# The last three attentions written out in pairs, and two small products of TensorE at another place in its step

**Profiler page.** How to read it: one execution, slowest core, us unless ns; L and a number is a source line. 1 busy time by engine, 2 the same in 40 slices (tenths; PEclk the granted TensorE clock), 3 DMA queues, 4 the chain that set the end, 5 groups by cost and what they waited for, 6 DMA issues and landing times.

```text
span 775.4 us, 12750 instructions
## 1 busy us (share of the span) xinstructions
PE 563.2 (73%) x2710; PEld 367.9 (47%) x2757; DVE 670.4 (86%) x2670; ACT 561.6 (72%) x679; POOL 453.2 (58%) x397
## 2 busy tenths in 40 slices
PE   0586578777787778777777777877778777877775
PEld 0572235444454444455445444545445444445544
DVE  8835899989989988998999998999899898899875
ACT  1799987777777876777776876778777787677610
POOL 3002576666665766667666576667665776666661
PEclk9989788878887887887887887887888788788876
DMA  8987999999999999999999999999999999999820
GB/s 327 412 305 292 417 411 411 413 416 415 414 413 415 416 416 413 414 415 416 415 414 414 419 412 416 415 414 416 415 414 414 415 415 416 414 415 415 331 56 20
DMA packets 53315, 299.09 MB, mean 386 GB/s; under 512 B 11071, under 2 KB 12735, under 8 KB 20530
## 3 DMA queue, kind: packets, MB, share of 16 engines
q1 hardware_dynamic: 41010, 281.36, 88.6%
q0 software_dynamic: 12288, 17.55, 6.4%
HBM read 298.78 MB, written 8.52 MB: 396 GB/s over the span
## 4 chain that ended last, share of the span: by engine, by line
PE 33%; DMA 31%; DVE 13%; ACT 11%; issue 9%; POOL 1%; DVEq 1%; ACTq 0%; SPq 0%; POOLq 0%
DMA adj_ring<-in_adj_dram 31%; PE words L1211 13%; PE summed L1248 8%; ACT edge L544 5%; PE words L1200 4%; DVE edge L749 3%; ACT edge L550 3%; DVE work L933 3%; PE small L1233 2%; PE summed L1245 2%; PE summed L1249 2%; DVE work L867 1%; DVE share_more L921 1%; PE words L1173 1%; DVE work L937 1%
## 5 line engine op out<-in xcount | busy, mean ns | idle before, releaser
L496 POOL DMA_INDIRECT near_all<-table,index x320 | 369.8, 1156 | 161.2 <-issue 161.2
L1211 PE MATMUL words<-edge,eye_bits 128*128 128x512 bf16 x978 | 265.5, 410 | 10.4 <-ACT edge L550 5.7
L544 ACT ACTIVATE edge<-adj_ring 128x2048 bf16<-128x2048 f32 x128 | 243.7, 1905 | 6.6 <-DMA adj_ring<-in_adj_dram 5.4
L550 ACT ACTIVATE edge<-edge 128x2048 bf16<-128x2048 bf16 x128 | 244.4, 1910 | 4.0
L1211 PEld LDWEIGHTS words<-edge,eye_bits 128*128 128x128 bf16 x1024 | 102.7, 114 | 147.7 <-issue 64.9
L749 DVE TENSOR_SCALAR edge<-adj_ring 128x2048 bf16<-128x2048 f32 x128 | 158.0, 1235 | 8.6 <-DMA adj_ring<-in_adj_dram 8.6
L502 POOL DMA_INDIRECT near_all<-table,index x64 | 76.5, 1196 | 143.9 <-issue 109.2
L1233 PE MATMUL small<-child_more,work 128*128 128x44 f32 x128 | 29.9, 327 | 152.1 <-DVE work L867 152.1
L1248 PE MATMUL summed<-work,eye 128*128 128x128 f32 x640 | 127.9, 373 | 1.2 <-DVE work L937 1.2
L1248 PEld LDWEIGHTS summed<-work,eye 128*128 128x128 f32 x640 | 118.3, 279 | 1.4 <-DVE work L937 1.4
L1233 PEld LDWEIGHTS small<-child_more,work 128*128 128x128 f32 x128 | 23.3, 228 | 156.5 <-DVE child_more L861 156.5
(11 more groups left out here) (103 smaller groups left out, 765.8 us busy)
## 6 DMA issues: line engine op xcount, KB each, us to landing
adj_ring<-in_adj_dram SPq DMA_DIRECT2D x256, 1024.0 KB, 18.7
near_all<-table,index POOLq DMA_INDIRECT x384, 5.6
table<-near_all SPq DMA_DIRECT2D x4, 1056.0 KB, 5.2
x_all<-in_x_dram SPq DMA_DIRECT2D x4, 1024.0 KB, 10.2
out_dram<-x_all SPq DMA_DIRECT2D x3, 1024.0 KB, 17.9
out_dram<-x_all SPq DMA_DIRECT2D x1, 512.0 KB, 23.3
out_dram<-x_all SPq DMA_DIRECT2D x1, 256.0 KB, 2.0
out_dram<-x_all SPq DMA_DIRECT2D x4, 64.0 KB, 1.6
```

Of the source, the lines that this page charges most:

```text
L496: pool.indirect_dma_start(near[k][:, s, :], None, table, bass.IndirectOffsetOnAxis(ap=index[k][:, s:s + 1].bitcast(U32), axis=0), bounds_c ...
L544: nc.scalar.activation(edge[b][:, q * CHUNK:(q + 1) * CHUNK], adj_ring[:, b * CHUNKS + q, :], ACT.Sign) \
L550: nc.scalar.activation(edge[b][:, q * CHUNK:(q + 1) * CHUNK], edge[b][:, q * CHUNK:(q + 1) * CHUNK], ACT.Relu).then_inc(edges_by_scalar, 1)
L1211: done = nc.tensor.matmul(words[b][:, h * BANK:(h + 1) * BANK], eye_bits[:, c, :], edge[b][:, at:at + BANK], start=False, stop=(c == BITS ...
```

**Timings so far.**

| what | value |
|---|---|
| median of 3 runs | 778.25 us (777.6 to 778.36) |
| profiled execution, its own time | 777.24 us |
| span of its trace | 775.4 us |
| busy: VectorE, TensorE, ScalarE, GpSimd | 670.4, 563.2, 561.6, 453.2 us |
| DMA share and GB/s, 611.2 to 700 us | 1.01, 415 |
| DMA share and GB/s, 720 to 730 us | 0.97, 397 |
| DMA share and GB/s, 740 to 750 us | 0.14, 29 |
| granted TensorE clock, 611.2 to 700 us; 740 to 750; 750 to 760 | 0.83; 0.98; 0.50 |

**Reference program.**

```python
# x (8192, 128), adj (8192, 8192) of 0/1 with density 0.000488
h = jnp.maximum(_layernorm(x, axis=-1), 0.0)
wh = jnp.matmul(h, weight).reshape(n, H, OUT_PER_HEAD)       # H = 4, OUT_PER_HEAD = 32
logit_parent = jnp.einsum('nhf,hf->nh', wh, a_src)
logit_child = jnp.einsum('nhf,hf->nh', wh, a_dst)
e = jax.nn.leaky_relu(logit_parent[:, None, :] + logit_child[None, :, :], 0.2)
att = jax.nn.softmax(jnp.where(adj[..., None] > 0, e, -9e15), axis=1)
x = x + jnp.einsum('njh,jhf->nhf', att, wh).reshape(n, -1)
```

**Change tried.** The scratch of an attention becomes two sets, chosen by the tile's parity; the owner matrices `to_row` become four. The pipeline's steps end after step 65, and the attentions of tiles 61 and 62 are written out behind them, operation by operation in turn, followed by the first flag operations and then tile 63 alone. On TensorE, in every step, the sum of beginnings stands behind the first chunk of packing instead of the second, and the sending of shares behind the second instead of the third. `last` makes both tiles of a pair wait for the later one's product.

```diff
-        child_more = sb("child_more", [P, MORE, H], F32)
-        share_more = sb("share_more", [P, H, MORE], F32)
-        share_edge = sb("share_edge", [P, H], F32)
+        child_more = [sb(f"child_more{b}", [P, MORE, H], F32) for b in range(2)]
+        share_more = [sb(f"share_more{b}", [P, H, MORE], F32) for b in range(2)]
+        share_edge = [sb(f"share_edge{b}", [P, H], F32) for b in range(2)]
...
-        to_row = [work[b][:, FETCHED + 2, :] for b in range(2)]
+        to_row = [work[k % 2][:, FETCHED + 2 + 2 * (k // 2), :] for k in range(LISTS)]
...
-        child_back = small[1][:, 0:MORE * H]
-        share_sent = small[1][:, 64:64 + MORE * H]
+        child_back = [small[1][:, 128 * b:128 * b + MORE * H] for b in range(2)]
+        share_sent = [small[1][:, 128 * b + 64:128 * b + 64 + MORE * H] for b in range(2)]
...
-            for r in range(2 * LISTS):
-                step(TILES // LISTS + r // LISTS, r % LISTS)
+            for r in range(LISTED):
+                step(TILES // LISTS, r)
...
+            exponentials(TILES - 3, 1)
+            exponentials(TILES - 2, 0)
+            keep_out(TILES - 4, 0)
+            keep_out(TILES - 3, 1)
+            exponentials(TILES - 1, 1)
+            keep_out(TILES - 2, 0)
+            keep_out(TILES - 1, 1)
...
-                wait(dve, tile_summed, t - 1)
-                nc.vector.tensor_scalar(to_row[k % 2], place_one[:], edge_owner[k], None, ALU.is_equal) \
+                wait(dve, tile_summed, t - 3)
+                nc.vector.tensor_scalar(to_row[k], place_one[:], edge_owner[k], None, ALU.is_equal) \
...
+            def add_more_logits(t, b, last=None):
+                dve.wait_ge(child_returned, (t if last is None else last) + 1)
...
+            def leak_logits(t, b, last=None):
+                dve.wait_ge(logit_added, 2 * (t if last is None else last) + 2)
...
+            def pick_shares(t, k, last=None):
+
+                dve.wait_ge(share_returned, (t if last is None else last) + 1)
...
-            dve.wait_ge(edges_by_vector, TILES * len(VECTOR_CHUNKS))
-            dve.wait_ge(edges_by_scalar, TILES * len(SCALAR_CHUNKS))
+            three, two, one_left = TILES - 3, TILES - 2, TILES - 1
+            k3, k2, k1 = three % LISTS, two % LISTS, one_left % LISTS
+            uses = TILES // LISTS - 1
+            spread_child_out(three, k3, uses)
+            make_to_row(three, k3)
+            take_surplus(one_left, k1, TILES % 2)
+            spread_child_out(two, k2, uses)
+            make_to_row(two, k2)
+            split_codes(TILES, TILES % 2, TILES % LISTS)
+            add_logits(three, k3, uses)
+            join_codes(TILES)
+            add_logits(two, k2, uses)
+            make_index(TILES, TILES % LISTS)
+            for t, k in ((three, k3), (two, k2)):
+                add_more_logits(t, k % 2, two)
+            for t, k in ((three, k3), (two, k2)):
+                leak_logits(t, k % 2, two)
+            for t, k in ((three, k3), (two, k2)):
+                mask_logits(t, k)
+            for t, k in ((three, k3), (two, k2)):
+                find_max(t, k % 2)
+            for t, k in ((three, k3), (two, k2)):
+                shift_logits(t, k % 2)
+            for t, k in ((three, k3), (two, k2)):
+                sum_exps(t, k % 2)
+            for t, k in ((three, k3), (two, k2)):
+                invert_sums(t, k % 2)
+            for t, k in ((three, k3), (two, k2)):
+                make_shares(t, k % 2)
+            for t, k in ((three, k3), (two, k2)):
+                pick_shares(t, k, two)
+                sum_edge_share(t, k % 2)
+                multiply(t, k)
...
+            spread_child_out(one_left, k1, uses)
+            make_to_row(one_left, k1)
+            add_logits(one_left, k1, uses)
+            add_more_logits(one_left, k1 % 2)
+            leak_logits(one_left, k1 % 2)
+            mask_logits(one_left, k1)
+            find_max(one_left, k1 % 2)
+            shift_logits(one_left, k1 % 2)
             dve.wait_ge(short_turned, 1)
             nc.vector.tensor_scalar(flags[:], small[0][0:1, 0:TILES], float(P), None, ALU.is_gt) \
                 .then_inc(flags_made, 1)
+            sum_exps(one_left, k1 % 2)
+            invert_sums(one_left, k1 % 2)
+            make_shares(one_left, k1 % 2)
             dve.wait_ge(flags_made, 1)
             nc.vector.tensor_reduce(any_flag[:], flags[:], AX_X, ALU.max).then_inc(flags_made, 1)
+            pick_shares(one_left, k1)
+            sum_edge_share(one_left, k1 % 2)
+            multiply(one_left, k1)
             dve.wait_ge(flags_made, 2)
...
                     begin_words(packed, nk % 2)
-                    pack(packed, nk % 2, (0, 1))
+                    pack(packed, nk % 2, (0,))
                 if is_tile(listed):
                     sum_begin(listed, fk % 2)
                 if is_tile(packed):
-                    pack(packed, nk % 2, (2,))
+                    pack(packed, nk % 2, (1,))
                 if is_tile(attended):
                     send_shares(attended, ak)
                 if is_tile(packed):
-                    pack(packed, nk % 2, (3,))
+                    pack(packed, nk % 2, (2, 3))
...
+            of = {t: t % LISTS for t in range(TILES - LISTS, TILES)}
+            return_child(TILES - 3, of[TILES - 3])
+            return_child(TILES - 2, of[TILES - 2])
+            add_up(TILES - 4, of[TILES - 4])
+            send_shares(TILES - 3, of[TILES - 3])
+            send_shares(TILES - 2, of[TILES - 2])
+            add_up(TILES - 3, of[TILES - 3])
             pe.wait_ge(short_made, 1)
             nc.tensor.matmul(small[0][0:1, 0:TILES], ones_col[:], short[:], start=True, stop=True) \
                 .then_inc(short_turned, 1)
+            return_child(TILES - 1, of[TILES - 1])
+            add_up(TILES - 2, of[TILES - 2])
+            send_shares(TILES - 1, of[TILES - 1])
+            add_up(TILES - 1, of[TILES - 1])
```

More of the change, by code:

```diff
@@ L148, in gat_kernel @@
         edge_record = [sb(f"edge_record{k}", [P, CARRIED], F32) for k in range(LISTS)]
-        child_more = sb("child_more", [P, MORE, H], F32)
-        share_more = sb("share_more", [P, H, MORE], F32)
-        share_edge = sb("share_edge", [P, H], F32)
[L153 to L158, removed]
+        child_more = [sb(f"child_more{b}", [P, MORE, H], F32) for b in range(2)]
+        share_more = [sb(f"share_more{b}", [P, H, MORE], F32) for b in range(2)]
+        share_edge = [sb(f"share_edge{b}", [P, H], F32) for b in range(2)]
+        logit = [sb(f"logit{b}", [P, SLOTS, H], F32) for b in range(2)]
+        row_max = [sb(f"row_max{b}", [P, H], F32) for b in range(2)]
+        expd = [sb(f"expd{b}", [P, SLOTS, H], F32) for b in range(2)]
+        exp_sum = [sb(f"exp_sum{b}", [P, H], F32) for b in range(2)]
+        exp_inv = [sb(f"exp_inv{b}", [P, H], F32) for b in range(2)]
+        share = [sb(f"share{b}", [P, SLOTS, H], F32) for b in range(2)]
         work = [sb(f"work{b}", [P, 12, D], F32) for b in range(2)]
@@ L613, in keep_ends, with exponentials @@
                     .then_inc(ends_kept, 1)
-            def exponentials(t):
+            def exponentials(t, b):
                 act.wait_ge(logit_shifted, t + 1)
-                nc.scalar.activation(expd[:], logit[:], ACT.Exp).then_inc(exp_made, 1)
+                nc.scalar.activation(expd[b][:], logit[b][:], ACT.Exp).then_inc(exp_made, 1)
             def keep_out(t, b):
@@ L625, in step @@
                 now, nk, n = at(i, r)
-                attended, _, _ = at(i, r, ATTENDED)
+                attended, ak, _ = at(i, r, ATTENDED)
                 listed, fk, _ = at(i, r, LISTED)
@@ L634, in step @@
                     if q == SCALAR_CHUNKS[0] and is_tile(attended):
-                        exponentials(attended)
+                        exponentials(attended, ak % 2)
                     if q == SCALAR_CHUNKS[0] and is_tile(listed):
@@ L860, in spread_child_out @@
                 dve.wait_ge(edge_gathered[k], 16 * before + 16)
-                nc.vector.scalar_tensor_tensor(child_more[:], slot_of[:].unsqueeze(2).to_broadcast([P, MORE, H]),
+                nc.vector.scalar_tensor_tensor(child_more[k % 2][:], slot_of[:].unsqueeze(2).to_broadcast([P, MORE, H]),
                                                edge_begin[k], near[k][:, OWN:FETCHED, D:ROW].to_broadcast([P, MORE, H]),
@@ L874, in add_logits @@
                 dve.wait_ge(gathered[k], 16 * OWN * before + 16 * OWN)
-                nc.vector.tensor_tensor(logit[:, 0:OWN, :], near[k][:, 0:OWN, D:ROW],
+                nc.vector.tensor_tensor(logit[k % 2][:, 0:OWN, :], near[k][:, 0:OWN, D:ROW],
                                         parent[:, one(t), :].to_broadcast([P, OWN, H]), ALU.add) \
                     .then_inc(logit_added, 1)
-            def add_more_logits(t):
-                dve.wait_ge(child_returned, t + 1)
-                nc.vector.tensor_tensor(logit[:, OWN:SLOTS, :], child_back.rearrange("p (s h) -> p s h", h=H),
```

(72 more changed lines are left out.)

**Effect.** The edit saved 0.51% of the run time.

The kernel takes 774.0 us (median of 10 runs, 772.28 to 777.47) against 778.31 us before (10 runs, 777.52 to 779.79); the ratio is 0.9949, with a 95% interval of 0.9933 to 0.9965. The whole change was timed a second time beside the last experiment and gave 0.9935 (0.9921 to 0.9949). The profiled execution after took 774.05 us, near its median. That of before took 777.24 us, less than any of its ten timed runs, so the two traces show 3.2 us of the 4.3 us between the medians.

What follows compares the result with a forecast made beforehand. The prediction took the kernel to be bound by the stream of adj up to about 730 us. The order's 0.9 us and the pairs' 1.3 us made 2.2 us together, hence 776.0 us, range 774.3 to 777.8.

Steps and rivals of the forecast that it cites:

- a small gain from the order: Step without loads: four packing matmuls leave the path before the sending of shares, 0.89 us, counted as 0.9 us.
- a small gain from the pairs: Last three attentions: tiles 61 and 62 together pay the previous tile's sum once; tile 63 starts near 761.8, gaining 1.3 us.
- the loop: Up to about 730 us: bound by the stream of adj, so nothing expected from the loop itself.
- the edge row: Tail: tile 62's edge row, fetched at 749.76, lands after about 3 us, at 753; tile 62 cannot start before.
- The flags in front of tile 63: Tail: flag operations now ahead of tile 63 add 1.1 us, within about 8.8 us from tile 62's row to tile 63.
- The strongest way to the other side: Tail: edge row lands at 755.5, TensorE stalls; pair loses 1.2 us, order gains nothing, 779.4 us; slower had 0.08.

Runs made afterwards that it cites:

- the last experiment: Against the paired tail alone, old TensorE order: in steps 8 to 63 four of five neighbour slots not multiplied on VectorE; 774.78 us, ratio 0.9954.

**Why the prediction was right in its time, at the edge of its range, and which steps of it were wrong.**

The forecast was a small gain from the order and a small gain from the pairs, together 2.2 us, for 776.0 us. The kernel takes 774.0 us, 4.3 us less than before, just below the lower end of the stated range, 774.3 us. The direction and both sources were right; the sum was half of what came, because the pairs were sized too small and the loop was put at nothing.

**The main cause.** Two gains of about equal size. The written-out tail with its pairs, put alone into the kernel before, brings it to 0.9975 of its time, some 2 us. TensorE's new order alone brings it to 0.9978, some 1.7 us. Together they bring 0.9949 and, timed a second time, 0.9935. In the two traces, which are 3.2 us apart, nearly the whole difference lies behind the loop: from the first step that loads nothing to the last output it took 36.70 us before and takes 33.55 after, 0.9 us less in the two steps behind the loop and 2.2 less in the last three attentions.

**The pairs: a gain, mis-sized, and not by the step that was named.** An attention has two small products on TensorE: the child's return, which brings the surplus neighbours' values back to the rows that own them, and the sending of shares, which takes the rows' shares to the surplus neighbours. The prediction said that two attentions side by side pay once for the sum of the previous tile that TensorE does between the two, and sized it at 1.3 us. From tile 61's start to the last output staged it was 19.75 us before and is 17.54 us after, and 17.74 with the paired tail alone: 2.0 to 2.2 us. But before tile 63's return the chain after still holds both sums that the chain before held, tile 60's (2.13 us without its ends) and tile 61's (2.50 us). What has left the path is tile 62's own return, sending, picks and products, which now run beside them. From the end of tile 61's products to the start of tile 63's return it was 6.54 us (757.07 to 763.61) and is 3.28 us (757.82 to 761.10). The chain of waits of the kernel before has that return at:

```profile
763.61 0.62 PE small L1233 x2
```

Of these 3.3 us, 1.1 are lost to the wait for tile 62's edge row and 0.4 to the second return and sending in front of tile 61's products. Tile 63 itself then takes 0.5 us less, because the sum of tile 62 runs at the higher clock there (1.28 us instead of 2.30) and no longer holds it. The mis-sized term is the edge row. The prediction had it land about 3 us after its fetch and tile 62 start 2.0 us behind tile 61; it landed after 2.5 us, and tile 62 started 1.1 us behind.

**The flags in front of tile 63: a wrong step.** They were counted with 1.1 us on the path, along with the picks and products of both tiles. The path after goes another way: the products of tile 61, then its sum on TensorE (2.50 and 0.43 us from 757.87), and only behind it the flags' small product (0.30 us) and the return of tile 63's child, because TensorE's program has them in this order. The timeline of the kernel after has VectorE's flag operations inside the time of that sum.

```profile
757.87 2.50 PE L1304 MATMUL summed<-work,eye 128*128 128x128 f32 x10 [0.95 <-DVE work L945]
...
759.07 0.41 DVE L1056 TENSOR_REDUCE fullest<-list_ends 128x64 f32<-128x256 f32 x1
...
760.17 0.23 DVE L1064 SCALAR_TENSOR_TENSOR short<-fullest,surplus_bits 128x64 f32<-128x64 f32 x1
...
760.72 0.37 PE L1347 MATMUL small<-short,ones_col 128*1 128x64 f32 x2
```

The last of VectorE's, `short`, is done at 760.40, before the sum of tile 61 ends, so these 1.3 us cost nothing here; only the 0.30 us on TensorE do. The total came out near the estimate by chance: 9.03 us from tile 62's start to tile 63's, where 8.8 had been summed up. In the trace of the kernel whose new order stood behind the loop only, this sum ran at the higher clock (1.38 us for its ten records, 1.6 us with its ends), and there TensorE did wait for the flags, 0.98 us; they are hidden only behind the slow sum.

```profile
760.36 0.27 PE L1348 MATMUL small<-short,ones_col 128*1 128x64 f32 x2 [0.98 <-DVE short L1064]
```

**The order in the first step behind the loop, which loads nothing any more: right, and helped by the clock.** Its worth was put at 0.89 us, the four packing products that stand in front of the sending of shares. With the old order the step took 9.25, 9.28 and 9.29 us in three kernels; with the new one 8.37 us in two kernels whose TensorE had the same granted clock over that stretch, 0.83. That is 0.9 us. In the kernel after it took 7.85 us, at a clock of 0.99, and 7.83 at 1.00 when it was traced again; the further 0.5 us goes with the clock, which the prediction did not reckon with. (With the old order and less work in the loop the clock was 0.66 there, and the step took 9.95 us.) The next step grows from 7.70 to 8.16 us (it took 7.93 in the other kernels, 8.17 in the second trace): VectorE now comes to the edge record before it is there (it is written by 742.59, and VectorE takes it up at 742.62), and the sending of shares takes 0.66 us at the lower clock instead of 0.42. What holds the path there is no longer TensorE but GpSimd: tile 62's edge row is fetched behind five fetches of neighbours, 1.0 us each with gaps of 0.3, and its fetch now follows the last of them after 0.31 us, where with the paired tail and the old order GpSimd still waited 1.57 us for its index. From the start of the step without loads to tile 62's start it is 18.28 and 18.29 us with the paired tail and the old order there, 17.64 with the new one at the same clock, and 17.09 in the kernel after. So of the 0.9 us some 0.65 reach tile 62, and with the higher clock it is 0.55 us more.

**The loop: by the times, wrong.** "I expect nothing from the loop itself" was read from DMA engines that had no gap. But a share of 1.01 was compatible with a chain of engines that was as long as the stream of adj's loads: of the chain before, DMA held 31%, after 61%. With the new order in the loop alone, beside the paired tail, the kernel took 775.25 us; without it, everything else equal, 776.88 us, and the traces of the two take the same time behind the loop, 35.00 and 34.95 us. Eight of the nine runs of the first lie below the median of the second. With VectorE's work in the loop cut instead, by four of five multiplications, it took 774.78 us, and ScalarE and VectorE waited 47 and 34 us for adj instead of 4 and 7. By their ratios (0.9957 and 0.9954, against 0.9975) slack in the loop is worth about 1.5 us. The intervals overlap at their ends (0.9957 with 0.9941 to 0.9972, against 0.9975 with 0.9962 to 0.9988). The whole change, too, is at 0.9949 and 0.9935, where the same kernel with the old order in the loop is at 0.9961, but there the traces differ by 1.1 us behind the loop (34.61 against 33.55), so this pair says little of the loop itself.

**What stays open.** Where in the loop that time is lost is not seen in a trace. The first step behind the loop begins at 734.01 us before and at 734.19 after. With the paired tail alone it begins at 732.99, but that trace is of the fastest of twelve runs, 774.19 us. The stream's last stretch gives no sign either: 397 GB/s before and 409 after, but 396 in the second trace of the whole change and 405 with the old order in the loop. Nor is it shown how much of the loop's part goes through TensorE's clock, which rose with the slack in every kernel that had it.

**The strongest way to the other side** was that tile 62's edge row lands only after 5.7 us, while TensorE stalls on the surplus count in front of the earlier product. The row landed after 2.5 us. TensorE did wait for the count: 0.4 us in the step without loads. It cost nothing, since the shares that come next were ready only at 740.05 and their sending began at 740.10.

**What to carry to other kernels.**

A DMA share of 1 says that the stream has no gap, not that the engines have slack: read from the chain, and from what the first consumers of the stream wait for, whether the two are tied; if they wait for next to nothing, shortening the chain may still gain, as the times here say. Behind the last load, write down an in-order engine's queue and see what stands in front of the next tile's product: two tiles side by side took the second tile's own steps off the path here, not the sums. Before new work is counted on the path, look at what the other engine's queue does in that time: here 1.3 us of flags hid behind a sum of 2.9 us, and no longer did when the clock made that sum 1.6 us long.

**What the runs showed of the hardware.**

In the kernel after, four packing products took 1.82 us from 728.53, and the next four, of the same shape, 0.89 us from 730.50, with one small product between them. That is 0.455 and 0.22 us for each product of 512 columns, a factor of two: the lower and the higher of TensorE's two levels, 1.2 and 2.4 GHz. The Trainium skill, in "TensorE: Matmul & The Clock Gate", section "Part 1: The HAM clock gate", lists these two states of the clock, and gives 426.7 and 215.7 ns from start to start for such a product; the trace agrees within 7%.

What wasn't expected is that TensorE in the loop with the new order, which does the same products, was granted a higher clock: 0.81, 0.81 and 0.82 before and 0.86, 0.87 and 0.85 after, for 80 to 300, 300 to 500 and 500 to 700 us. With the old order and less work for VectorE it was 0.83, 0.83 and 0.85. In the tail, 750 to 760 us, both had 0.50, and the ten records of a tile's sum took 2.34 us (before, from 758.57), where 1.28 us are seen at the higher level (after, from 761.57).

A fetched edge row landed 2.48 us after its fetch when the stream had ended; the median of all the fetches is 5.6 us.
